# The short tile's dense sum of a graph convolution, split in four parts over the dense targets of the short hops

## The diff under test

In the short hops the short tile's sum is no longer done in one piece when its turn comes. Source tiles 0 to 5 are summed right behind dense target 14, ahead of the gathered steps that follow that target, source tiles 6 to 11 behind target 16, 12 to 17 behind 18, and the rest, source tiles 18 to 24, at the old place. The projection that opens the sum moves to the first part (in layer 0 it is started, in `started`, while target 13 is summed). The accumulator of the short tile is now always bank 6 in these hops, and the other dense targets of a short hop share banks 0, 1, 2 and 5, where they had bank 6 as well. Entries that were worked at given places inside the short tile's sum (`within`) come ahead of its last part.

```diff
--- before.py
+++ after.py
@@ -68,6 +68,7 @@
 LONGER = {2: 5, 4: 8, 5: 10, 7: 13, 8: 15, 10: 18, 12: 20, 14: 23, 15: 25, 17: 28, 18: 30}
 LAST = {2: 2, 4: 5, 6: 7, 8: 10, 10: 13, 12: 15, 14: 18, 16: 20, 17: 22, 18: 25}
 LAG = 3
+TAILED = {14: 6, 16: 12, 18: 18}
 LATER = (0, 2, 5, 9, 10, 15)
 AHEAD = 9
 BEHIND_P = {6: (4, 5), 7: (6,)}
@@ -131,11 +132,13 @@
             steps = FIRST if (L, k) == (0, 2) else LONGER if (L, k) in LONG else LAST if (L, k) == (2, 0) else STEPS
             for i, t in enumerate(dense(L, k)):
                 if L == 0:
-                    if i + 1 < len(dense(L, k)):
+                    if i + 1 < TD:
                         out.append(("S", 0, k, dense(L, k)[i + 1]))
-                    elif k > 0:
+                    elif i + 1 == len(dense(L, k)) and k > 0:
                         out.append(("S", 0, k - 1, DENSE[0]))
                     out += [("S", 0, k, tile_of(st)) for st in sequence(L, k)[at:steps.get(i, at)] if st % GV == 0]
+                    if i == min(TAILED) - 1 and (L, k) not in LONG:
+                        out.append(("S", 0, k, NT - 1))
                 out.append(("P", L, k, t))
                 if k == 0 and L < 2:
                     out += [("P", L + 1, 3, c) for c in fresh]
@@ -613,8 +616,11 @@
                 b = PAIRED[t]
             elif (L, k, t) == (0, 2, 0) or k < 3 and t not in dense(L, k):
                 b = 7
+            elif k < 3 and t == NT - 1:
+                b = 6
+                free.append(free.pop(free.index(b)))
             else:
-                b = next(i for i in free if not few or i < 5)
+                b = next(i for i in free if (not few or i < 5) and (i < 6 or k == 3 or (L, k) in LONG))
                 free.remove(b)
                 free.append(b)
             bank_of[e] = b
@@ -1320,6 +1326,24 @@
                                    stop=last_step(st), skip_group_check=True)
                 mm.then_inc(S["s_ps" if last_step(st) else "s_gm"], 1)
 
+            def tail_blocks(L, k, first, last):
+
+                e = pe_no[(L, k, NT - 1)]
+                acc, src = PB[e], V[vbuf[(L, k + 1)]]
+                if first == 0:
+                    if L == 0:
+                        pe.wait_ge(S["s_pm"], s_no[(L, k, NT - 1)] + 1)
+                    else:
+                        emptied(p_of[user[e]])
+                        tail(L, k, acc)
+                    if (L, k) == (0, 1):
+                        pe.wait_ge(S["s_at"], len(DENSE))
+                for a in range(first, last):
+                    pe.matmul(acc[0:HALF, 0:F], AT[:, a, TC:TC + HALF], src[:, a, 0:F], start=False, stop=False,
+                              skip_group_check=True)
+                    pe.matmul(acc[HALF:P, 0:F], AT[:, a, TC:TC + HALF], src[:, a, F:512], start=False,
+                              stop=(a == NT - 2), skip_group_check=True)
+
             def work(it, within={}):
 
                 if it[0] == "G":
@@ -1358,9 +1382,9 @@
                     if t == NT - 2:
                         turned()
                     return
-                if L == 0:
+                if L == 0 and (k == 3 or t < NT - 1):
                     pe.wait_ge(S["s_pm"], s_no[(L, k, t)] + 1)
-                elif e in user:
+                elif e in user and (k == 3 or t < NT - 1):
                     emptied(p_of[user[e]])
                 if (L, k, t) == (0, 1, 0):
                     pe.wait_ge(S["s_ev"], NG)
@@ -1371,19 +1395,14 @@
                 elif k == 3:
                     pe.wait_ge(S["s_tl"], t_no[(L, t)] + 1)
                 acc = PB[e]
-                if L > 0:
+                if L > 0 and (k == 3 or t < NT - 1):
                     mm = tail(L, k, acc) if t == NT - 1 else project(L, k, t, acc)
                 if k < 3 and t == NT - 1:
                     src = V[vbuf[(L, k + 1)]]
-                    if (L, k) == (0, 1):
-                        pe.wait_ge(S["s_at"], len(DENSE))
-                    for a in range(NT - 1):
-                        for other in within.get(a, ()):
+                    for place in sorted(within):
+                        for other in within[place]:
                             work(other)
-                        pe.matmul(acc[0:HALF, 0:F], AT[:, a, TC:TC + HALF], src[:, a, 0:F], start=False, stop=False,
-                                  skip_group_check=True)
-                        pe.matmul(acc[HALF:P, 0:F], AT[:, a, TC:TC + HALF], src[:, a, F:512], start=False,
-                                  stop=(a == NT - 2), skip_group_check=True)
+                    tail_blocks(L, k, max(TAILED.values()), NT - 1)
                     mm = pe.matmul(acc[0:HALF, 0:F], AT[:, NT - 1, TC:TC + HALF], src[:, NT - 1, 0:F], start=False,
                                    stop=True, skip_group_check=True)
                 elif k < 3:
@@ -1442,6 +1461,10 @@
                     within, starts = {}, []
                 elif it[:3] != ("P", 0, 3) or t >= 6:
                     work(it)
+                if it[0] == "P" and k < 3 and t in TAILED and (it[1], k) not in LONG:
+                    ends = [0, *TAILED.values()]
+                    at = list(TAILED).index(t)
+                    tail_blocks(it[1], k, ends[at], ends[at + 1])
                 if it[:3] == ("P", 0, 3):
                     for gi in BEHIND_P.get(t, ()):
                         build(gi)
```

## The computation

```python
def _tagconv(x, src, dst, norm, W, b):
    out = x @ W[0]
    h = x
    for k in range(1, K + 1):
        msg = norm[:, None] * h[src]
        h = jax.ops.segment_sum(msg, dst, num_segments=x.shape[0])
        out = out + h @ W[k]
    return out + b
h = jax.nn.relu(_tagconv(x, src, dst, norm, W1, b1))
h = jax.nn.relu(_tagconv(h, src, dst, norm, W2, b2))
x = _layernorm(x + _tagconv(h, src, dst, norm, W3, b3), axis=-1)
```

## The kernel as it stood

| | |
|---|---|
| time, median of 3 runs | 1262.61 us (1261.82 to 1262.76) |
| the profiled execution's own time | 1261.82 us |
| its span in the profile | 1260.1 us |
| mean granted clock of TensorE | 0.993 |
| TensorE busy | 1231.0 us (98%) |
| VectorE busy | 629.1 us (50%) |
| ScalarE busy | 395.4 us (31%) |
| GpSimd busy | 849.1 us (67%) |

### Profiler output for the unedited kernel

One profiled execution on the slowest core, in us unless ns is written; L12 is line 12 of the kernel. 1 busy time (PEld: TensorE's weight loads), 2 busy tenths in 40 slices (PEclk: granted clock), 3 DMA queues, 4 the chain that ended last, 5 costly groups with the idle time before them and its releaser, 6 DMA issues.

```text
span 1260.1 us, 19518 instructions
## 1 busy us (share of the span) xinstructions
PE 1231.0 (98%) x7413; PEld 603.9 (48%) x7413; DVE 629.1 (50%) x1552; ACT 395.4 (31%) x916; POOL 849.1 (67%) x937
## 2 busy tenths in 40 slices
PE   5999999999999999999999999999999999999997
PEld 4655554444444444444444454444444544454443
DVE  7876663444455555433444345555433433354655
ACT  7676774422333331111221122222111111112222
POOL 8677775777377745776577657772777477747773
PEclk8999999999999999999999999999999999999999
DMA  5343343544255553444354335553444344435553
GB/s 183 109 126 114 112 125 104 154 134 131 76 142 154 145 121 104 131 130 122 110 153 132 115 105 148 147 151 86 130 130 129 94 131 129 126 91 151 152 162 90
DMA packets 110071, 160.05 MB, mean 127 GB/s; under 512 B 43720, under 2 KB 82226, under 8 KB 109971
## 3 DMA queue, kind: packets, MB, share of 16 engines
q0 software_dynamic: 40480, 110.54, 31.3%
q1 hardware_dynamic: 69416, 48.13, 12.8%
q10 hardware_dynamic: 74, 0.05, 0.0%
HBM read 120.51 MB, written 32.10 MB: 121 GB/s over the span
## 4 chain that ended last, share of the span: by engine, by line
PE 92%; DVE 3%; POOL 3%; issue 1%; ACT 1%; DMA 1%; POOLq 0%; DVEq 0%; ACTq 0%
PE pb L1405 68%; PE pb L1266 7%; PE pb L1319 4%; PE pb L1268 3%; PE pb L1161 2%; PE pb L1285 2%; POOL GB L942 2%; PE pb L1410 1%; PE pb L1291 1%; PE pb L1383 1%; PE pb L1194 0%; DVE V L1744 0%; DMA GB<-vh,KS 0%; POOL gT L825 0%; DVE stat L1632 0%
## 5 line engine op out<-in xcount | busy, mean ns | idle before, releaser
L942 POOL DMA_INDIRECT GB<-vh,KS x837 | 806.4, 963 | 382.0 <-issue 248.0
L1405 PE MATMUL pb<-V,A 128*128 128x512 f16 x4104 | 945.2, 379 | 0.0
L1405 PEld LDWEIGHTS pb<-V,A 128*128 128x128 fp8e4 x4104 | 394.8, 98 | 431.5 <-issue 8.7
L1789 DVE SCALAR_TENSOR_TENSOR pb<-pb,cst,t 128x256 f32<-128x256 f32 (+1 forms) x200 | 97.7, 489 | 364.4 <-ACT t L1120 364.4
L1120 ACT ACTIVATE t<-pb,cst 128x256 f32<-128x256 f32 (+1 forms) x224 | 105.0, 469 | 433.4 <-PE pb L1410 399.9
L1266 PE MATMUL pb<-Whl,gT 128*128 128x512 f16 x384 | 134.7, 381 | 2.0 <-DVE gT L1730 1.4
L1761 DVE SCALAR_TENSOR_TENSOR V<-V,pb 128x256 f16<-128x256 f16 (+1 forms) x200 | 83.8, 421 | 82.2 <-ACT V L1090 82.0
L1090 ACT ACTIVATE V<-pb 128x256 f16<-128x256 f32 (+1 forms) x200 | 75.9, 383 | 140.1 <-DVE pb L1789 139.9
L1268 PE MATMUL pb<-Whl,gT 128*128 128x256 f16 x384 | 104.7, 273 | 0.0
L1632 DVE TENSOR_REDUCE stat<-V 128x1 f32<-128x256 f16 x225 | 91.3, 412 | 0.2
L1780 DVE TENSOR_REDUCE ast<-A 128x1 f32<-128x610 uint8 x100 | 77.8, 778 | 0.0
(11 more groups left out here) (227 smaller groups left out, 682.3 us busy)
## 6 DMA issues: line engine op xcount, KB each, us to landing
vh<-V SPq DMA_DIRECT2D x216, 128.0 KB
GB<-vh,KS POOLq DMA_INDIRECT x837, 2.8
xr<-in_x SPq DMA_DIRECT2D x24, 128.0 KB, 2.9
out<-g SPq DMA_DIRECT2D x24, 128.0 KB, 1.9
xr<-in_W SPq DMA_DIRECT2D x22, 128.0 KB, 2.4
V<-in_xt SPq DMA_DIRECT2D x5, 512.0 KB, 5.8
gT<-w SPq DMA_TRANSPOSE x46
V<-in_xt SPq DMA_DIRECT2D x1, 640.0 KB, 3.9
```

The costliest lines, as they stand in the source:

```text
L942: pool.indirect_dma_start(GB[:, slot, :], None, vh[vbuf[(L, k + 1)]][:, :], bass.IndirectOffsetOnAxis(ap=KS[:, p:p + 1], axis=0))\
L1405: mm = pe.matmul(acc[:, :], A8[:, a, t * P:(t + 1) * P], src[:, a, :], start=False, stop=(n == NT - 1), skip_group_check=True)
L1789: dve.scalar_tensor_tensor(hi, hi, cst[0:r, 1, t:t + 1], lt, ALU.mult, ALU.add).then_inc(S["s_d1"], 1)
```

## On the chip

Run time went up by 0.52%.

| | before | after |
|---|---|---|
| time, median of 8 runs | 1262.85 us (1261.82 to 1264.32) | 1269.12 us (1268.35 to 1270.99) |
| profiled execution | 1261.82 us | 1268.99 us |
| its span | 1260.1 us | 1267.3 us |

The ratio is 1.0052, 95% interval 1.0041 to 1.0063: 6.3 us slower, where 3.3 us had been forecast.

What follows compares the result with a forecast made beforehand. TensorE was taken to set the pace where the change acts. 16 drains ahead of the end (about 1.7 us) plus a 1.6 us later end gave +3.3 us, 1265.9 us, range 1263.4 to 1267.9.

Steps and rivals of the forecast that it cites:

- The later end of the last hop: Last hop: twelve pairs (1.3 us) and the projection (about 0.3 us) come ahead of dense target 18's end, delaying it 1.6 us.
- The changes of width: Six short hops: each new part adds one drain, 18 of about 0.1 us; 16 ahead of the end, about 1.7 us.
- The banks: Short hops: the four banks left to dense targets should not stall, an eviction taking far less than three targets; no cost.
- TensorE's waits where the change acts: Where the change acts: TensorE's waits for gathered rows and for evictions add up to a few tenths.

## Afterwards

### Why the prediction was too low

It forecast a slower kernel for the right two reasons, and 3.3 us of the 6.3. A third cost it had ruled out, and of the two it named it had mis-sized the terms.

**The main cause of the outcome.** The slowdown is made up of three costs. The split makes TensorE change between full-width, 64-wide and 32-wide matmuls more often, and leaves the halves of the short tile's sum unequal: by the traces 0.68 us in each of the four short hops between layer 0's and the last, 2.7 us, and 0.24 us in layer 0's. In the last hop it puts work ahead of the end of dense target 18, on which the closing chain of normalisations hangs: 2.2 us. And taking bank 6 from the dense targets makes TensorE wait 1.86 us for a bank at the start of layers 1 and 2: 0.66 us net each, 1.3 us. The sum is 6.5 us, and the medians stand 6.3 us apart. With the split in the last hop alone the kernel took 1264.4 us against 1262.6, with the split everywhere else 1267.2 us, and with bank 6 given back to the early targets 1267.7 us, where the whole change takes 1269.1.

**The later end of the last hop: right, and too small.** The forecast was 1.6 us for twelve pairs and the projection that now come ahead of the end of target 18, plus two changes of width, some 1.8 us. It measured 2.19 us in the trace and 1.8 us in the run of this hop alone. The mechanism held: from the last matmul of target 18 to VectorE's turn on the short tile it is 6.10 us in both traces, and TensorE's own last matmul has slack (2.28 us before, 3.68 us after). Two terms were mis-sized. The changes of width ahead of that end are four more, not two (0.19 us). And the projection puts four matmuls in a row on one half, 0.44 us and not 0.3. With the twelve pairs (1.31 us) and the slower start of two 64-wide stretches (0.06 us) the terms give 2.18 us.

**The changes of width: the price right, the count wrong.** The price read off the trace of the kernel before was about 0.1 us, and it measured 0.093 us (starts 0.202 us apart for 0.109), also at the change from 32 to 64 wide, where 0.12 us had been read; 16 such changes at 0.1 us are 1.6 us, not the 1.7 us of the forecast. This step failed on the assumption that each new part stands between full width and a 32-wide batch, one change more. In layers 1 and 2 the batch behind targets 14 and 18 (in the last hop behind 14 alone) opens a new gathered tile and so begins with a full-width projection, which makes it two more. A hop of these layers but the last has 25 changes where it had 20. Besides, each 64-wide stretch starts its second pair 0.03 us late, and the first part has ten matmuls on the one half of the partitions beside eight on the other, where the undivided sum had 28 beside 27. 5 x 0.093 + 3 x 0.03 + 0.11 = 0.67 us, and 0.68 us was measured; the forecast had 0.3 us. Two runs bear on it: three parts more cost 0.22 us each in the trace (1274.2 us in all), and moving the parts behind that projection, with everything else the same, took 0.10 to 0.11 us from each of them. In layer 0, where the projections are done elsewhere, the hop has two more changes instead of five, and takes 0.24 us longer in each of the five traces of kernels that split it by three parts.

The Trainium skill, "TensorEngine Tiling (Array Packing)", section "Key Properties", says that a change of the tiling mode drains TensorE, while moving between tiles of one mode does not. The traces agree: 0.093 us between widths, and pairs on the two halves start together every 0.109 us within one.

**The banks: the step that was wrong outright.** The prediction held that four banks would do, since an eviction is much shorter than the three targets in between. That is so inside a hop, where no wait for a bank shows. At the start of layers 1 and 2 no three targets stand in between. By the table that hands out the banks, the new layer's first target takes the bank that came free five accumulations back, that of the new layer's projection of tile 16; but TensorE works the projections of tiles 17, 18 and 23 inside that first target's sum, hence after it has taken its bank. So a single gathered batch stands between the projection of tile 16 and the wait for its bank. TensorE waited 1.86 us, twice, while VectorE and ScalarE still had that bank to empty. The full cost did not stay: the start 1.60 us late was paid back by 0.94 us, as later waits for turned values grew shorter or fell away. Those waits were there before: the prediction put TensorE's waits where the change acts at a few tenths, and the trace of the kernel before has waits of 0.26, 0.44 and 0.72 us at each of these two starts. Giving bank 6 to the early targets removed both waits of 1.86 us and 1.4 us of the time.

**The clock, which nobody had in the sum.** In three of the five profiles that have the two bank waits (the change on both chips, six parts, all hops but the last, parts behind the projection), the granted clock fell from 2.4 to 1.2 GHz within 0.9 us after one of the waits had ended, for 3.4 us, and the trace lost 1.1 to 1.3 us by that. None of the three profiles without them (before, bank 6 given back, last hop alone) has such a fall between the kernel's first 35 us and its end. The two slowest of the change's eight runs, 1270.97 and 1270.99 us, have a mean granted clock of 0.990 where the others have 0.992 or 0.993; that fits such a fall, but these runs have no trace that would show it. The spread of the times doesn't tell the kernels apart: 1.5 to 2.6 us with the waits, 0.7 to 0.8 us for the two altered kernels without them, but 1.2 to 2.5 us for the kernel before. How often the change itself pays was not measured, as neither of its two profiles shows a fall, and that the wait brings the fall about rests on these eight profiles alone. The Trainium skill, "TensorE: Matmul & The Clock Gate", section "A second HAM failure mode: psum-queue depth-cycling", tells of a kernel whose short stops of TensorE between groups of matmuls on PSUM banks made the clock go back and forth between its two levels. The three profiles agree in part: each has one fall behind a stop of 1.86 us, and no going back and forth.

**What stays open.** When layer 1 starts, the traces stand up to 0.6 us behind that of the kernel before, besides what the split costs: waits for gathered rows and at the kernel's start come and go there between runs, and no run isolates them. Why the clock fell behind three of the ten waits and not behind the other seven isn't shown either.

### What to carry to other kernels

Before a block of narrow matmuls is cut up and moved, count the changes of width it makes at its new places, from the instruction that really comes next, projections included: where TensorE never idles each costs about 0.09 us, and a busy share of 98% doesn't show it. Then ask on what the chain hangs that ends last. Here it hung on the last long sum: work moved ahead of that sum delayed all that followed it, and as TensorE had slack behind the sum, shortening its work there gave nothing back. Whether one bank fewer will do is decided in the order in which TensorE really works, at the place where a bank's last user stands closest ahead of its next: here a change of layer, and not the steady state.

### What the runs showed of the hardware

A wait of 1.86 us, in a TensorE whose other waits at that point of the kernel were 0.44 us at most, was followed by a fall of the granted clock to half in three of ten cases, for 3.4 us and 1.1 to 1.3 us of loss. So where it happens, a wait that costs 0.66 us net costs 1.7 to 1.9 us.

The two halves of a 64-wide pair run side by side: each start stands 0.109 us behind the last on its own half. A stretch whose halves have unequal counts is as long as the longer one: ten matmuls beside eight, between two full-width stretches, moved what follows by 1.32 us, where 10 x 0.109 us, two changes of width at 0.093 us and 0.03 us for the slower start of the second pair give 1.31 us.
